# Moving three weight tiles in SBUF by other fillers, in an attention and channel-mix kernel

## The edit

One filler behind the weights `m` and `kf` becomes three: 480 bytes per partition behind `m` and `kf`, 448 behind `v`, 384 behind `r`, in place of 448 bytes behind `m` and `kf`. The tiles in between are whole multiples of 512 bytes. The instructions and their order stay as they are.

| stage | streamed | loaded | streamed behind loaded, bytes modulo 512: before | after |
|---|---|---|---|---|
| v | `w_hi_v`, `w_lo_v` | `x_hi`, `x_lo` | 192 | 224 |
| gate | `w_hi_r`, `w_lo_r` | `mixr_hi`, `mixr_lo` | 192 | 160 |
| channel mix | `w_hi_vf`, `w_lo_vf` | `act_hi`, `act_lo` | 192 | 32 |
| attention | `v_hi`, `v_lo` | `pT_hi`, `pT_lo` | 192 | 192 |

```diff
         sb("filler_d", [P, 40])
         w_hi, w_lo = {}, {}
-        for names in (("m", "kf"), ("v", "r", "vf")):
+        for names in (("m", "kf"), ("v",), ("r",), ("vf",)):
             w_hi.update({n: sb(f"w_hi_{n}", [P, NC, D], F32R) for n in names})
             w_lo.update({n: sb(f"w_lo_{n}", [P, NC, D], F32R) for n in names})
-            if "m" in names:
-                sb("filler_e", [P, 112])
+
+            if names[0] != "vf":
+                sb(f"filler_{names[0]}", [P, {"m": 120, "v": 112, "r": 96}[names[0]]])
```

## The program it belongs to

```python
xn = layernorm(x)                                  # without scale and bias
k, q, v = xn @ Wk.T + bk, xn @ Wq.T + bq, xn @ Wv.T + bv
scores = (q @ k.T) * 256 ** -0.5                   # per batch, causal
attn = softmax(scores) @ v
xp = xn shifted by one position, first row zero
xr = mu_r * xn + (1 - mu_r) * xp
xk = mu_k * xn + (1 - mu_k) * xp
ffn = sigmoid(xr @ W_r.T) * (square(relu(xk @ W_k.T)) @ W_v.T)
out = x + attn + ffn
```

## The kernel as it stood

| | |
|---|---|
| time, median of 3 runs | 357.98 us (357.88 to 358.19) |
| the profiled execution, its own time | 358.38 us |
| its span | 356.6 us |
| granted TensorE clock (share of full speed) | 1.0 |
| PE busy (share of the span) | 351.5 us (99%), 2441 matmuls |
| PEld busy | 328.7 us (92%) |
| DVE, ACT, POOL busy | 318.6 (89%), 271.6 (76%), 211.8 us (59%) |
| chain of waits | PE 93%, DVE 3%, POOL 1%, ACT 1% |

### One profiled run, no edit

How to read it: one execution, slowest core, us unless ns; L and a number is a source line. 1 busy time by engine, 2 the same in 40 slices (tenths; PEclk the granted TensorE clock), 3 DMA queues, 4 the chain that set the end, 5 groups by cost and what they waited for, 6 DMA issues and landing times.

```text
span 356.6 us, 7104 instructions
## 1 busy us (share of the span) xinstructions
PE 351.5 (99%) x2441; PEld 328.7 (92%) x2441; DVE 318.6 (89%) x674; ACT 271.6 (76%) x609; POOL 211.8 (59%) x176
## 2 busy tenths in 40 slices
PE   8999999999999999999999999999999999999996
PEld 6888899999899999989999999999999999999996
DVE  3899999899999989999998999999899999687855
ACT  4889779596977959687795968779597887958650
POOL 5364838295682839558283855828486482747551
DMA  8505655684764768484575847647573644746003
GB/s 263 187 23 133 165 153 141 191 195 131 163 202 113 182 173 191 120 182 146 161 177 176 182 130 156 179 153 175 183 161 91 152 136 136 173 130 135 0 2 118
DMA packets 130291, 53.15 MB, mean 149 GB/s; under 512 B 108618, under 2 KB 126544, under 8 KB 130256
## 3 DMA queue, kind: packets, MB, share of 16 engines
q1 hardware_dynamic: 129552, 52.18, 55.8%
q10 hardware_dynamic: 544, 0.52, 0.4%
q0 software_dynamic: 160, 0.01, 0.0%
HBM read 27.14 MB, written 25.56 MB: 148 GB/s over the span
## 4 chain that ended last, share of the span: by engine, by line
PE 93%; DVE 3%; POOL 1%; ACT 1%; issue 1%; DVEq 0%
PE psum L291 29%; PE psum L293 29%; PE psum L292 29%; PE psum L341 2%; PE psum L411 2%; POOL act_lo L942 1%; PE psum L373 1%; DVE neg_max L792 1%; PE psum L359 1%; PE psum L334 0%; DVE mixr L707 0%; DVE stats L664 0%; DVE x_lo L684 0%; POOL act L938 0%; PE psum L436 0%
## 5 line engine op out<-in xcount | busy, mean ns | idle before, releaser
L927 POOL TENSOR_TENSOR x_all<-x_all,gate 128x512 f32<-128x512 f32 x30 | 38.8, 1316 | 90.6 <-DVE x_all L812 90.6
L611 ACT ACTIVATE probs<-psum,neg_max 128x512 f32<-128x512 f32 (+1 forms) x64 | 33.5, 527 | 36.4 <-DVE neg_max L792 36.3
L904 POOL TENSOR_TENSOR mixk_lo<-mixk,mixk_hi 128x1024 fp32r<-128x1024 f32 x15 | 36.2, 2410 | 20.7 <-ACT mixk_hi L554 20.7
L291 PE MATMUL psum<-v_hi,pT_hi 128*128 128x256 f32 x160 | 45.6, 285 | 0.0
L292 PE MATMUL psum<-v_lo,pT_hi 128*128 128x256 f32 x160 | 44.3, 277 | 0.0
L293 PE MATMUL psum<-v_hi,pT_lo 128*128 128x256 f32 x160 | 44.3, 277 | 0.0
L942 POOL TENSOR_TENSOR act_lo<-act,act_hi 128x512 fp32r<-128x512 f32 x31 | 39.5, 1300 | 0.0
L904 POOL TENSOR_TENSOR mixr_lo<-mixr,mixr_hi 128x1024 fp32r<-128x1024 f32 x16 | 38.4, 2400 | 1.3 <-ACT mixr_hi L554 1.3
L291 PE MATMUL psum<-w_hi_vf,act_hi 128*128 128x256 f32 x128 | 36.1, 282 | 0.5 <-POOL act_lo L942 0.5
L938 POOL TENSOR_TENSOR act<-relu 128x512 f32<-128x512 f32 x32 | 32.8, 1047 | 5.8 <-ACT relu L618 5.8
L291 PE MATMUL psum<-w_hi_r,mixr_hi 128*128 128x256 f32 x128 | 36.1, 282 | 0.0
(11 more groups left out here) (129 smaller groups left out, 1270.0 us busy)
## 6 DMA issues: line engine op xcount, KB each, us to landing
prob_rows<-probs SPq DMA_DIRECT2D x15, 640.0 KB, 2.9
raw_w<-prob_rows SPq DMA_DIRECT2D x60, 160.0 KB, 4.2
x_all<-in_L_attn_x SPq DMA_DIRECT2D x15, 512.0 KB, 4.7
out<-x_all SPq DMA_DIRECT2D x15, 512.0 KB, 4.2
xn_rows<-xn SPq DMA_DIRECT2D x14, 512.0 KB, 2.6
raw_qk<-xn_rows SPq DMA_DIRECT2D x56, 128.0 KB, 3.3
x_all<-in_L_attn_x SPq DMA_DIRECT2D x2, 256.0 KB, 3.8
out<-x_all SPq DMA_DIRECT2D x4, 128.0 KB, 1.7
```

The lines of the kernel that those rows point to most:

```text
L291: nc.tensor.matmul(dst, s_hi, m_hi, start=(n == 0), stop=False)
L611: nc.scalar.activation(probs[:, PROB_AT[i]:PROB_AT[i] + (i + 1) * P], score_tile(i, (i + 1) * P), ACT.Exp, bias=neg_max[:, i:i + 1], accum ...
L904: nc.gpsimd.tensor_tensor(lo[:, :, :], whole[:, :, :], f32(hi[:, :, :]), ALU.subtract).then_inc(lo_ready, 1)
L927: nc.gpsimd.tensor_tensor(x_all[:, b % SLOTS, two, :], x_all[:, b % SLOTS, two, :], gate[b % 2][:, two, :], ALU.add).then_inc(y_ready, 1)
```

## Timing with the edit

Change in run time: +0.20%.

| | before | after |
|---|---|---|
| time, median of 22 runs each | 358.17 us | 358.87 us |
| ratio (95% interval) | | 1.0020 (1.0014 to 1.0026) |
| the profiled execution, its own time / its span | 358.38 / 356.6 us | 359.09 / 357.3 us |
| granted TensorE clock | 1.0 | 1.0 |

The kernel became 0.7 us slower, 0.2%. The page after has the same make-up: PE's busy time and the span both grow by 0.7 to 0.8 us, and the chain lies on PE as before. (`kernel.py` is one line longer, so L291 of before is L292 here.)

The account below looks back on a forecast made before the run. TensorE was taken to bound the kernel, with only the spacing of 1152 matmuls able to change. Two of three stages coming down 4.6 ns a matmul would gain 3.5 us from 358.0, giving 354.5 us, range 352.2 to 361.0.

Parts of the forecast that it names:

- no change at all: Case that none of v, gate and channel mix reaches the lower matmul spacing: the time stays at 358.0 us.
- TensorE sets the end: Whole kernel: TensorE busy 351.5 of 356.6 us, the chain of waits on it for 93%; only matmul spacing can act.
- two spacings for one layout: Attention at 192 bytes: 113.2 ns per 256-column matmul in one batch, 117.9 ns in the last; the three stages at 117.9.
- the phase between weight load and stream: In the matmul stages: claimed to decide the spacing together with the addresses, 113.2 or 117.9 ns; no separate size given.
- another offset could bring a stage to the lower spacing: In v, gate and channel mix: 4.6 ns less per matmul; 5.3 us over 1152 if all three come down.
- two hits of three: Two of v, gate and channel mix come down by 4.6 ns: gain 3.5 us, 354.5 us, held likeliest.
- The strongest way to the other side: In the three stages: new offsets make load and stream collide more, losing 1152 x 4.6 ns: 363.3 us; slower had 0.28.
- load and stream disturb each other in reading SBUF: In the streaming matmuls: weight load and stream both read SBUF at once, assumed to disturb each other; no separate size given.

## Afterwards

### Why the prediction was wrong

The prediction was 354.5 us, faster, with 0.52 on it; the time is 358.87 us against 358.17, slower by 0.20%, which had 0.28. The range of 352.2 to 361.0 holds it, but not by its mechanism: the gain that it counted on did not come in any of the three stages, and for that case it had written no change at all, 358.0 us.

**What held.** TensorE sets the end, and only the spacing of matmuls (from start to start) could move: the differences between the stages' starts add up to +0.74 us, the span grew by 0.73 us. There are two spacings for one layout, about 117.8 and 113.3 ns for 256 columns, and what ran ahead of a stage (its entry) decides together with the addresses. The prediction read that from attention, which ran at either, and called it the phase between weight load and stream. That the entry matters is shown by one extra float32 matmul of 128 columns ahead of each stage, with the layout of before: v, gate and channel mix went from 117.8 to 113.3 ns after six matmuls in every mid-run batch. The gate of the last batch did not.

**The step that failed.** The prediction took it that another offset could bring a stage to the lower spacing, said that no row shows which, and still counted two hits of three as likeliest, 768 matmuls x 4.6 ns = 3.5 us of gain. That term came out as a loss of 0.34 us over the three stages. It was the other way round: of the four offsets tried (the bytes, modulo 512, by which the streamed weights lie behind the loaded operand), 192, the one left behind, is the only one at which the lower spacing was seen. With the short matmul ahead the new offsets stayed at 118.3 (v), 118.3 (gate) and 116.7 ns (channel mix) where 192 ran at 113.3, and in the traces of all kernels none of 176 passes of these stages at a new offset (one pass is one stage in one batch) ended at the lower spacing, against 84 of 208 at 192. The clue lay in the trace of the kernel before: attention held 113.2 ns at 192, and in the first batch the gate and the channel mix themselves, at 192, ended at 113.3 ns. So this offset was known to carry the lower spacing, and for the three others nothing said that they do. What the three stages lacked before was the entry, not the offset.

**The main cause of the loss.** At the new offsets the three stages did not reach the lower spacing in any batch, and without it an offset only chooses among spacings 3 to 5% above it: 118.3 (v), 118.9 (gate) and 116.9 ns (channel mix) where 192 gave 117.8. The choices of this change cost a little more than they give, 0.053 us in each mid-run batch. The gate at 160 bytes costs 0.41 us over the run; set alone it cost 0.40 us and the kernel took 358.57 us, 0.62 above before. v at 224 costs 0.17 us. Channel mix at 32 bytes gains 0.24 us for itself, but the scores, which run behind it and did not move, lose 0.42 us; with channel mix alone at 32 they lost 0.34 us, against 0.16 gained. The small terms (t +0.10, the last attention -0.12) cancel.

**The gain that was lost.** v at 224 ends in such a way that a channel mix left at 192 falls to 113.2 ns after five matmuls: 0.89 us less, and a kernel with v alone moved took 357.38 us, faster by 0.15%. In the change channel mix moved to 32 and got 0.24 us of that. With only its weights put back at 192 the kernel took 357.92 us, even with before (ratio 0.9996, 0.9987 to 1.0004).

**The strongest way to the other side** was named as more collisions, 4.6 ns on each of 1152 matmuls, 363.3 us. The direction was right, the size was not: the two stages that slowed lost 0.4 and 1.1 ns a matmul (0.17 and 0.41 us over 384), the third gained 0.6. The collisions themselves are not shown, and the scores' share of the loss, 0.42 us in a stage that nothing was moved in, was in no term of the prediction.

**What stays open.** That load and stream disturb each other in reading SBUF was assumed and is not shown: the runs show only that the spacing depends on where the weights lie modulo 512 bytes and on what ran before. The loaded operands were never moved, so whether the place relative to them counts, or the weights' own place modulo 512, is not told apart. The Trainium skill, TensorE: Matmul & The Clock Gate, section "Step-by-step: what each phase is for", says that TensorE has two independent read ports, so that loading the next weights takes no read bandwidth from the running matmul. No run here shows the ports, and none decides whether the 5 ns between 118.3 and 113.3 arise there or elsewhere. Which entry leads to the lower spacing at 192 has no rule here either: behind the same short matmul the gate reached it in 15 batches and not in the last. The stage sums come from one profiled execution of each kernel and do not match the medians to a tenth: with channel mix back at 192 the span is 0.5 us below before, the median 0.1 us; the profiled execution of before, 358.38 us, was itself 0.2 us above its median.

### What to carry to other kernels

Where TensorE runs back to back and small weight loads overlap the stream, compare the spacing of identical matmuls in all stages and at the run's ends: if the same shape and offset runs at two spacings, look at the entry before the addresses. Move one operand at a time and read the stage behind it too, since a stage can hand its loss or its gain to one whose operands stayed put. Look at the first batch too, where waits give a stage other entries than mid-run: here it held the good spacing of two of the stages. An offset at which the trace shows the good spacing once is worth more than three that no row shows. An extra matmul is no cure for a bad entry here: it brought the lower spacing and cost 6.9 us in all.

### What the runs showed of the hardware that was not expected

The lower spacing once entered is kept to the end of the stage unless a wait breaks into it, and a stage can find it within six matmuls behind another stage (channel mix behind v at 224), with no stall between. The starts in the records do not show which of the two spacings will hold: in the kernel before, the weight load of the next matmul is recorded within 0.01 us of the start of the running one in v, at 117.9 ns, and in attention, at 113.2 ns, alike. Timeline of both engines, v and then attention:

```profile
182.09 0.28 PE L292 MATMUL psum<-w_lo_v,x_hi 128*128 128x256 f32 x1
182.09 0.19 PEld L293 LDWEIGHTS psum<-w_hi_v,x_lo 128*128 128x128 f32 x1
...
191.08 0.28 PE L293 MATMUL psum<-v_hi,pT_lo 128*128 128x256 f32 x1
191.08 0.19 PEld L291 LDWEIGHTS psum<-v_hi,pT_hi 128*128 128x128 f32 x1
```

What differs is the recorded length of the loads: from 182.0 to 184.0 us, in v, those of `x_lo` average 192 ns and those of `x_hi` 188; from 191.0 to 193.5 us, in attention, all average 188. Whether that is cause or effect is not shown.

Moving weights by a multiple of 512 bytes cost nothing that shows: the gate moved so with v alone at 224 took 45.66 us (45.76 before), channel mix with the gate alone at 160 took 45.26 us (45.32).
